# Last graph layer: the second pre-layer folded into the convolution and post-layer weights, and the message-table stage re-buffered

### What is the reference?

```python
h = jax.nn.relu(x @ pre_w1 + pre_b1) @ pre_w2 + pre_b2        # [12500, 256]
src, dst = (edge_index[0], edge_index[1])
msg = jax.nn.relu(h[src] @ conv_w + conv_b)                    # per edge
agg = jax.ops.segment_sum(msg, dst, num_segments=h.shape[0])   # [12500, 256]
h = jnp.concatenate([h, agg], axis=-1)                         # [12500, 512]
out = jax.nn.relu(h @ post_w1 + post_b1) @ post_w2 + post_b2
return jnp.tanh(out)
```

### Which lines change?

The second pre-layer has no nonlinearity behind it. Its weights are multiplied on the chip, once, into `conv_w` and into the upper half of `post_w1`, and its bias is taken through both into `conv_b` and `post_b1`. The stage stores the first hidden tile in place of the second. The convolution uses `w2c = pre_w2 @ conv_w`, the output stage `w2p = pre_w2 @ post_w1[0:256]`. `hT`, `hidden1` and the PSUM tiles of the two products that remain get two buffers, and TensorE's order for group g becomes: transpose of g+2, first pre-layer of g+1, convolution of g. One more weight load (`post_w1_upper`) stands before the stage.

```diff
 @block.tensor
 def _(pe):
-    pe.wait_ge(s_w, 48)
+    pe.wait_ge(s_w, 64)
+    for kb in range(2):
+        for mb in range(2):
+            last = pe.transpose(pt[:, kb, mb * P:(mb + 1) * P], w2[:, mb, kb * P:(kb + 1) * P], self.ident[:])
+    last.then_inc(s_wt, 1)
+    for mb in range(2):
+        for kb in range(2):
+            pe.matmul(pb[:, 0, mb:mb + 1], wp[:, kb, mb * P:(mb + 1) * P], b["pre_b2"][:, kb:kb + 1],
+                      start=kb == 0, stop=kb == 1)
+    for kb in range(2):
+        pe.matmul(pb[0:1, 1, :], b["pre_b2"][:, kb:kb + 1], wc[:, kb, :], start=kb == 0, stop=False)
+    pe.matmul(pb[0:1, 1, :], ones[:, 0:1], rowb["conv_b"][:], start=False, stop=True).then_inc(s_wm, 1)
+    pe.wait_ge(s_wc, 1)
+    for n, w in enumerate((wc, wp)):
+        if n:
+            pe.wait_ge(s_wo, 3)
+        for mb in range(2):
+            for kb in range(2):
+                last = pe.matmul(pw[:, mb, :], w2t[:, kb, mb * P:(mb + 1) * P], w[:, kb, :], start=kb == 0, stop=kb == 1)
+        last.then_inc(s_wm, 1)
+    pe.wait_ge(s_wo, 4)
...
     def product(g, i):
-        more = not (isinstance(g, int) and g == groups - 1)
-        if more:
-            turn(g + 1, 1 - i)
+        left = groups - g if isinstance(g, int) else groups
+        if left > 2:
+            turn(g + 2, i)
+        if left > 1:
+            one(g + 1, 1 - i)
         pe.wait_ge(s_a1, 2 * g + 2)
-        if not first(g, 1):
-            pe.wait_ge(s_a2, 2 * g)
-        for m in range(2):
-            for k in range(2):
-                last = pe.matmul(p2[:, m, :], w2[:, k, m * P:(m + 1) * P], a1[:, k, :], start=k == 0, stop=k == 1)
-        last.then_inc(s_2, 1)
-        if more:
-            one(g + 1)
-        pe.wait_ge(s_a2, 2 * g + 2)
-        if not first(g, 1):
-            pe.wait_ge(s_q, g)
+        if not first(g, 2):
+            pe.wait_ge(s_q, g - 1)
         for j in range(2):
             for k in range(2):
-                pe.matmul(p3[:, j, :], a2[i][:, k, j * P:(j + 1) * P], wc[:, k, :], start=k == 0, stop=False)
-            last = pe.matmul(p3[:, j, :], ones[:], rowb["conv_b"][:], start=False, stop=True)
+                pe.matmul(p3[i][:, j, :], a1[i][:, k, j * P:(j + 1) * P], w2c[:, k, :], start=k == 0, stop=False)
+            last = pe.matmul(p3[i][:, j, :], ones[:], rowb["conv_b"][:], start=False, stop=True)
         last.then_inc(s_3, 1)
...
 @block.scalar
-        nc.scalar.activation(hT[:], p0[0:D, 0, :], ACT.Copy).then_inc(s_h, 1)
+        nc.scalar.activation(hT[i][:], p0[0:D, 0, :], ACT.Copy).then_inc(s_h, 1)
+    def hidden(g, i):
+        if not (isinstance(g, int) and g == groups - 1):
+            copy(g + 1, 1 - i)
         a.wait_ge(s_1, g + 1)
-        if not first(g, 1):
-            a.wait_ge(s_2, g)
+        if not first(g, 2):
+            a.wait_ge(s_3, g - 1)
+            a.wait_ge(s_ho[i], (g - i) * 8)
         for m in range(2):
-            nc.scalar.activation(a1[:, m, :], p1[:, m, :], ACT.Relu, bias=b["pre_b1"][:, m:m + 1]).then_inc(s_a1, 1)
+            nc.scalar.activation(a1[i][:, m, :], p1[i][:, m, :], ACT.Relu, bias=b["pre_b1"][:, m:m + 1]).then_inc(s_a1, 1)
...
 @block.vector
+    v.wait_ge(s_wt, 1)
+    v.tensor_copy(w2t[:], pt[:]).then_inc(s_wc, 1)
+    v.wait_ge(s_wm, 1)
+    v.tensor_tensor(b["post_b1"][:], b["post_b1"][:], pb[:, 0, 0:2], ALU.add).then_inc(s_wo, 1)
+    v.tensor_copy(rowb["conv_b"][:], pb[0:1, 1, :]).then_inc(s_wo, 1)
+    v.wait_ge(s_wm, 2)
+    v.tensor_copy(w2c[:], pw[:]).then_inc(s_wo, 1)
+    v.wait_ge(s_wm, 3)
+    v.tensor_copy(w2p[:], pw[:]).then_inc(s_wo, 1)
     def evac(g, i):
-        v.wait_ge(s_2, g + 1)
-        if not first(g, 2):
-            v.wait_ge(s_ho[i], (g - i) * 8)
-            v.wait_ge(s_3, g - 1)
-        for m in range(2):
-            v.tensor_scalar(a2[i][:, m, :], p2[:, m, :], b["pre_b2"][:, m:m + 1], None, ALU.add).then_inc(s_a2, 1)
         v.wait_ge(s_3, g + 1)
         if not first(g, 2):
             v.wait_ge(s_qo[i], (g - i) * 8)
-        v.tensor_scalar(q[i][:], p3[:], 0.0, None, ALU.max).then_inc(s_q, 1)
+        v.tensor_scalar(q[i][:], p3[i][:], 0.0, None, ALU.max).then_inc(s_q, 1)
...
 # output stage, TensorE
-                src = HD[i][:, k, :] if k < 2 else aT[:, k - 2, :]
-                last = pe.matmul(p1[:, m, :], w1[:, k, m * P:(m + 1) * P], src, start=k == 0, stop=k == 3)
+                src, wk = (HD[i][:, k, :], w2p[:, k, :]) if k < 2 else (aT[:, k - 2, :], w1[:, k, :])
+                last = pe.matmul(p1[:, m, :], wk[:, m * P:(m + 1) * P], src, start=k == 0, stop=k == 3)
```

More of the change, by code:

```diff
@@ L1949, in _, with message_table @@
                     v.memset(ones[:], 1.0).then_inc(s_o, 1)
-            self.message_table(b, rowb, ones)
+            w2p = sb("pre_post_w", [P, 2, HID])
+            self.message_table(b, rowb, ones, w2p)
             self.message_sums(rows)
-            self.output(b, rowb, ones, pw2, rows)
-    def message_table(self, b, rowb, ones):
+            self.output(b, rowb, ones, pw2, rows, w2p)
+    def message_table(self, b, rowb, ones, w2p):
         nc, t = self.nc, self.t
@@ L1961, in message_table @@
             w2 = sb("pre_w2", [P, 2, HID])
+            w2t = sb("pre_w2_turned", [P, 2, HID])
             wc = sb("conv_w", [P, 2, HID])
+            wp = sb("post_w1_upper", [P, 2, HID])
+            w2c = sb("pre_conv_w", [P, 2, HID])
             xs = [sb(f"staged{i}", [P, 2, D]) for i in range(2)]
-            hT = sb("hT", [D, 2 * P])
-            a1 = sb("hidden1", [P, 2, 2 * P])
-            a2 = [sb(f"hidden2_{i}", [P, 2, 2 * P]) for i in range(2)]
+            hT = [sb(f"hT{i}", [D, 2 * P]) for i in range(2)]
+            a1 = [sb(f"hidden1_{i}", [P, 2, 2 * P]) for i in range(2)]
             q = [sb(f"messages{i}", [P, 2, HID]) for i in range(2)]
[L1968 to L1972, removed]
+            p0 = ps("ps0")
+            p1 = [ps(f"first_ps{i}") for i in range(2)]
+            p3 = [ps(f"conv_ps{i}") for i in range(2)]
+            pt, pw, pb = (ps(n) for n in ("turned_ps", "weights_ps", "biases_ps"))
+            s_w, s_s, s_p, s_t, s_h, s_1, s_a1, s_3, s_q = (sem(n) for n in (
+                "weights_in", "staged", "pe_passed", "transposed", "hT_copied", "first_ready", "hidden1_ready",
+                "conv_ready", "messages_ready"))
+            s_wt, s_wc, s_wm, s_wo = (sem(n) for n in ("weights_turned", "turned_copied", "weights_multiplied", "products_copied"))
+            s_sp, s_ap = sem("sp_passed"), sem("act_passed")
             s_ho = [sem(f"hidden_out{i}") for i in range(2)]
@@ L1980, in _ @@
                 def _(sp):
-                    for dst, src in ((w1[:], t["L3_gnn_pre_w1"]), (w2[:], halves(t["L3_gnn_pre_w2"])), (wc[:], halves(t["L3_gnn_conv_w"]))):
+                    for dst, src in ((w1[:], t["L3_gnn_pre_w1"]), (w2[:], halves(t["L3_gnn_pre_w2"])), (wc[:], halves(t["L3_gnn_conv_w"])),
+                                     (wp[:], halves(t["L3_gnn_post_w1"][0:HID, :]))):
                         sp.dma_start(dst, src).then_inc(s_w, 16)
                     def store(g, i):
-                        at, at2, n_a2, n_q = held(sp, g * 1, g * 2, 2 * g + 2, g + 1)
-                        sp.wait_ge(s_a2, n_a2)
+                        at, at2, n_a1, n_q = held(sp, g * 1, g * 2, 2 * g + 2, g + 1)
+                        sp.wait_ge(s_a1, n_a1)
                         sp.sem_inc(s_sp, 1)
-                        sp.dma_start(hidv[:, ds(at, 1), :], a2[i][:].rearrange("p m n -> p (m n)").unsqueeze(1)).then_inc(s_ho[i], 16)
+                        sp.dma_start(hidv[:, ds(at, 1), :], a1[i][:].rearrange("p m n -> p (m n)").unsqueeze(1)).then_inc(s_ho[i], 16)
                         sp.wait_ge(s_q, n_q)
@@ L2017, in turn, with one @@
                         last.then_inc(s_t, 1)
-                    def one(g):
+                    def one(g, i):
                         pe.wait_ge(s_h, g + 1)
-                        if not first(g, 1):
-                            pe.wait_ge(s_a1, 2 * g)
+                        if not first(g, 2):
+                            pe.wait_ge(s_a1, 2 * g - 2)
                         for m in range(2):
-                            last = pe.matmul(p1[:, m, :], w1[:, m * P:(m + 1) * P], hT[:], start=True, stop=True)
+                            last = pe.matmul(p1[i][:, m, :], w1[:, m * P:(m + 1) * P], hT[i][:], start=True, stop=True)
@@ L2048, in product @@
                         last.then_inc(s_3, 1)
                     turn(0, 0)
-                    one(0)
-                    chunks(pe, groups, 2, product, tail=1)
+                    turn(1, 1)
+                    one(0, 0)
+                    chunks(pe, groups, 3, product, tail=2)
                 @block.scalar
@@ L2056, in copy @@
                         a.wait_ge(s_t, g + 1)
-                        if not first(g, 1):
-                            a.wait_ge(s_1, g)
-                        nc.scalar.activation(hT[:], p0[0:D, 0, :], ACT.Copy).then_inc(s_h, 1)
```

(26 more changed lines are left out.)

### What does the profiler show before the change?

The page is one execution under the profiler, slowest core; times in us unless marked ns, Lnnn a source line. Parts: engine busy times, 40 slices in busy tenths (PEclk is TensorE's granted clock), DMA queues, the critical chain, the costliest instruction groups (busy, mean ns, idle before and its releaser), DMA issues. The chain is left out here.

```text
span 28857.4 us, 181766 instructions
## 1 busy us (share of the span) xinstructions
PE 11404.2 (40%) x49914; PEld 7762.9 (27%) x49914; DVE 8270.8 (29%) x13829; ACT 7397.8 (26%) x8336; POOL 21081.8 (73%) x18199
## 2 busy tenths in 40 slices
PE   0000000100000027776777777749999973000004
PEld 0000000100000014444444444437666652000003
DVE  1333333122222212223322233222322222333331
ACT  0000000000000004444444444538777740000001
POOL 5677776577777658888888888678888845777775
PEclk9999999655555557777777877869999976555557
DMA  2111111111111112222222222223333314566664
GB/s 75 28 29 29 29 29 32 15 25 25 25 28 25 20 22 28 29 28 31 37 28 29 29 28 38 24 50 53 51 50 49 49 27 145 183 184 189 186 189 126
DMA packets 2092322, 1657.18 MB, mean 57 GB/s; under 512 B 922363, under 2 KB 1892549, under 8 KB 2074261
## 3 DMA queue, kind: packets, MB, share of 16 engines
q0 software_dynamic: 1115008, 591.38, 16.6%
q10 hardware_dynamic: 818050, 577.62, 6.1%
q1 hardware_dynamic: 158354, 477.37, 4.8%
HBM read 955.08 MB, written 689.97 MB: 57 GB/s over the span
## 5 line engine op out<-in xcount | busy, mean ns | idle before, releaser
L716 POOL DMA_INDIRECT gathered<-gat_table,src_index x6250 | 6564.4, 1050 | 2180.6 <-issue 2114.3
L1195 POOL DMA_INDIRECT acc<-column_sums,sum_rows x4375 | 7070.4, 1616 | 1479.3 <-issue 1294.5
L1137 PE MATMUL node_sums<-placed_row,lane_values 128*128 128x392 f32 x11000 | 4178.5, 526 | 263.5 <-ACT placed_row L1126 197.1
L2121 POOL DMA_INDIRECT gathered<-message_table,src_index x3125 | 3129.3, 1001 | 1274.9 <-issue 1110.6
L1412 POOL DMA_INDIRECT gathered<-sheaf_table,src_index x3125 | 3177.4, 1017 | 1166.5 <-issue 877.6
L828 PE MATMUL histogram<-high_onehot,low_onehot 128*128 128x98 bf16 x3125 | 368.3, 279 | 8648.1 <-DVE high_onehot L742 6290.4
L828 PEld LDWEIGHTS histogram<-high_onehot,low_onehot 128*128 128x128 bf16 x3125 | 235.2, 131 | 8781.0 <-DVE high_onehot L742 6350.9
L1137 PEld LDWEIGHTS node_sums<-placed_row,lane_values 128*128 128x128 f32 x11000 | 2101.4, 201 | 1827.5 <-ACT placed_row L1126 395.2
L815 ACT ACTIVATE decays<-decays 128x375 f32<-128x375 f32 (+1 forms) x50 | 20.6, 412 | 8896.5 <-issue 6231.6
L1124 ACT ACTIVATE placed_row<-iota_rows,src_row_negative 128x1568 f32<-128x1568 f32 x1375 | 2191.0, 1593 | 228.8 <-PE node_sums L1137 142.9
L2138 DVE SCALAR_TENSOR_TENSOR gathered<-gathered,same 128x256 f32<-128x256 f32 x3000 | 1458.0, 486 | 2432.4 <-DVE gathered L2138 1587.3
(11 more groups left out here) (396 smaller groups left out, 19279.2 us busy)
## 6 DMA issues: line engine op xcount, KB each, us to landing
message_rows<-gathered ACTq DMA_DIRECT2D x250, 1600.0 KB
src_rows<-src_rows SPq DMA_DIRECT2D x225, 640.0 KB
src_rows<-src_rows SPq DMA_DIRECT2D x150, 960.0 KB
gathered<-gat_table,src_index POOLq DMA_INDIRECT x6250
gat_rows<-scanned ACTq DMA_DIRECT2D x25, 3375.0 KB
acc<-column_sums,sum_rows POOLq DMA_INDIRECT x4375
gat_rows<-scanned ACTq DMA_DIRECT2D x25, 2125.0 KB
start_values<-starts SPq DMA_DIRECT2D x50, 1062.5 KB
```

Source lines behind the costliest of these rows:

```text
L716: g.indirect_dma_start(G[b][:, j, :], None, tab, bass.IndirectOffsetOnAxis(ap=IX[b][:, j:j + 1], axis=0)).then_inc(s_g[b], 16)
L1137: last = pe.matmul(o.acc[:, m, 0:Q8 // 4], lane, o.OW[r][:, m * (Q8 // 4):(m + 1) * (Q8 // 4)], start=first(k, 1) and i == 0, stop=False, ...
L1195: g.indirect_dma_start(self.acc[i], bass.IndirectOffsetOnAxis(ap=o.IXS[b][:, j:j + 1], axis=0), o.SV[b][:, j, :], None, compute_op=ALU.add ...
L2121: g.indirect_dma_start(G[b][:, j, :], None, self.qtab, bass.IndirectOffsetOnAxis(ap=IX[b][:, j:j + 1], axis=0)).then_inc(s_g[b], 16)
```

### How fast was the old version?

| what | before |
|---|---|
| time, median of 3 runs | 28821.34 us (28809.2 to 28847.18) |
| profiled execution: its time / its span | 28859.11 us / 28857.4 us |
| TensorE busy over the span | 11404.2 us (40%) |
| VectorE (DVE) busy | 8270.8 us (29%) |
| ScalarE (ACT) busy | 7397.8 us (26%) |
| GpSimd (POOL) busy | 21081.8 us (73%) |
| mean granted TensorE clock | 0.748 of full |
| `messages` written by DVE, L2079: first and last start | 23721.1 and 24048.1 us |
| first and last start of the gathers' stage windows | about 24050 to 28480 us |

### Did it help?

The edit hardly moved the run time (+0.43%).

The change made the kernel slower: 28955.6 us (median, 28927.03 to 28986.81) against 28825.99 us (28809.2 to 28860.26), eight runs each, a ratio of 1.0043 with a 95% interval of 1.0032 to 1.0053. That is 130 us more where 88 us less had been forecast.

The account below looks back on a forecast made before the run. The prediction took TensorE to bound the message-table stage before and after the change: 98 us saved in the groups less 10 us net setup gives 88 us less, 28733 us, between 28698 and 28770.

Parts of the forecast that it names:

- TensorE sets the pace, and the stage's whole length is on the path.: Message-table stage: TensorE busy 327.97 of 335 us; the barrier behind the stage puts its whole length on the path.
- The change removes 1.82 us of product and most of 0.3 us of waiting from each group; I expect 4.6 us.: Message-table group loop: a group falls from 6.62 to 4.6 us, 49 groups x 2.0 = 98 us less.
- About 13 us of setup, of which some 3 come back in the slow first groups.: Message-table stage's start: weight products, copies and one more load add about 13 us; some 3 us return in half-clock first groups.
- The strongest way to the other side: the gaps that remain on TensorE make the chip withhold the full clock; 8.8 us a group, 28940 us.: Message-table stage at clock 0.50: about 8.8 us a group, 107 us more, 28940 us with setup; slower overall given 0.03.
- The gathers and the output stage: no change.: Behind the message-table stage: gathers and output stage do the same work as before, so no change expected.
- The chances.: Whole kernel: faster by over 0.2% 0.86, within 0.2% 0.11, slower 0.03.

### Why was the prediction wrong?

**The main cause, stated outright.** With the second pre-layer's product gone, the chip no longer granted TensorE its full clock in the message-table stage: 0.50 (1.2 GHz) in place of 0.96. A group takes 8.77 us in place of 6.81 although a third of its matrix instructions is gone, and the last layer up to its first gather takes 461.9 us in place of 359.9. What withholds the clock is how few rows of the array the remaining work uses. Of the 16 matrix instructions of 256 columns in a group, 8 are on 128 rows; the rest are on 16 rows (first pre-layer) and one row (bias). With eight unused matrix instructions a group added, the clock was 0.74 to 1.00 where they used 128 rows and 0.50 where they used one, at equal count, columns, place and number of pauses. With the bias product alone spread over 128 rows, the clock was 1.00, a group took 4.03 us and the kernel 28718.5 us, a ratio to before of 0.996 (0.9946 to 0.9974); that edit also took away four of the six short pauses of the weight loads in a group.

**"TensorE sets the pace, and the stage's whole length is on the path."** Right. PE is busy for 15.00 of 15 us after the change too, and the 102.0 us that the stage gained reach the end: the part behind it changed by 5.0 us.

**"The change removes 1.82 us of product and most of 0.3 us of waiting from each group; I expect 4.6 us."** The work was counted rightly, and this is still the step that failed: it priced the instructions that stay at the durations they had before (about 0.23 us each), as if the clock were a property of the chip and not of the mix of work. At the full clock the estimate was near: in the kernel with 48 full matrix instructions added ahead of the loop, the first group, still at the full clock, took 4.75 us. At the clock that the chip granted it was 8.77. Over 48 groups the 4.0 us between the two are 193 us, which is most of the 218 us between the forecast of 88 us less and the measured 130 us more.

**"About 13 us of setup, of which some 3 come back in the slow first groups."** The setup was sized rightly: from the layer's start to the first transposes of a group it is 23.15 us against 9.45, 13.7 more, of which 12.5 are the work on the weights (23679.88 to 23692.35). From those transposes to the first write of `messages` it then took 10.8 us against 16.2, so 5.4 us came back, more than forecast. The other 48 groups took 420.8 us against 327.0, which is 93.8 more. The three make up the stage's 102.0 us to within 0.1.

**"The strongest way to the other side: the gaps that remain on TensorE make the chip withhold the full clock; 8.8 us a group, 28940 us."** The outcome and the price were right: 8.77 us and 28955.6 us. It was given too small a chance, and the gaps don't suffice as its mechanism. TensorE had none that the busy share shows. The weight loads pause six times in a group of the changed kernel, for 0.42 to 0.65 us; they paused six times in a group of the kernel before too (for 0.33 us, once longer for a wait on DVE) with the clock at 0.96, and as often with the unused product on 128 rows as with it on one. Whether they add to what few rows do isn't shown. An engine with a busy share of 15.00 of 15 us was refused the full clock. The Trainium skill, page "TensorE: Matmul & The Clock Gate", Part 1, says that the clock gate follows how busy TensorE has been and that activity releases it. For the kernel before, whose clock rose from 0.50 to 1.00 in its second group with PE busy for 15.00 of 15 us, the trace agrees; the 0.50 at 15.00 of 15 us busy doesn't fit a reading by which busy time is activity, and the measurement decides.

**"The gathers and the output stage: no change."** Right within the scatter: 4802.1 us before and 4807.1 after, and the four experimental kernels, with the changed kernel's code from there on, took 4802.2 to 4813.4.

**The chances.** A chance of 0.03 for a slower kernel was too small for what the profile before held: the full clock wasn't kept throughout. In one window of 15 us (23820 to 23835) it was 0.77, with PE busy for 14.90 us, and in two others 0.89, though nothing in the loop changes from group to group. That profile can't say why it dipped; with the runs above, taking away eight of a group's sixteen instructions on all rows was the step to be wary of.

What stays open: whether the 16-row first pre-layer also holds the clock down (it wasn't changed, and the clock was at 1.00 with it once the bias used 128 rows); whether the rows of the weights or those of the streamed operand count, since every edit changed both together; why the kernel with the unused product on 128 rows held 0.91 (23720 to 24040) where the kernel before, with as many instructions on 128 rows, held 0.96; and 28 us of the 130, since the profiled pair shows 102.0 us in the stage and 5.0 us behind it. The spreads of the two kernels' times, 51 and 60 us, are wide enough to hold that rest.

### What carries over to other kernels?

Before removing work from a stage that TensorE bounds, read the granted clock there and ask what is left: products with a contraction of one or 16 rows occupy the engine as long as full ones (at the half clock, 3.62 us for eight instructions on one row as for eight on 128, and 2.07 us for four on 16 rows against 2.08). If removing full products leaves a loop with as many of those as of full ones, as here, price it at 1.2 GHz as well, and give that outcome a real chance. The dips in the kernel before (0.77 with PE busy for 14.90 of 15 us) may be an early sign of it; no run tested that. A bias product over a single row can be written over all 128 rows (1/128 times the bias, summed over the rows) at no extra instruction in the loop; here that alone turned a loss of 130 us into a gain of 112. Of the 4.7 us that a group became shorter, about 4.0 are the clock (8.77 to 4.75) and about 0.7 the pauses that went with it (4.75 to 4.03).

### What did the runs show of the hardware that was not expected?

- A busy share of 100% did not bring the full clock: 15.00 of 15 us busy at 0.50 in 27 windows one after another. With the bias product on 128 rows in place of one, the clock was 1.00 in every window from 23718 us to the end of the loop.
- The clock left quickly after dense work: in the second group behind 10.6 us of full products, four convolution instructions took 1.13 us and the next four, 1.9 us later, took 2.08, with no wait for data between them.
- A one-row product between full ones costs more than its own time. At the full clock each change between the two left 0.33 us of pause in the weight loads, and the same convolution with bias took 3.37 us with the one-row bias and 2.70 us with the bias on 128 rows. At 0.50 the pause was 0.65 us.
- Adding eight unused instructions on 128 rows to each group of the changed kernel made a stage that TensorE bounds 82.7 us shorter (379.2 against 461.9).
